# Loops written out, and the feed-forward's normalising, sort, entmax and rank gates rewritten

**Trace summary.** The page is one execution under the profiler, slowest core; times in us unless marked ns, Lnnn a source line. Parts: engine busy times, 40 slices in busy tenths (PEclk is TensorE's granted clock), DMA queues, the critical chain, the costliest instruction groups (busy, mean ns, idle before and its releaser), DMA issues.

```text
span 1229.0 us, 17256 instructions
## 1 busy us (share of the span) xinstructions
PE 1013.1 (82%) x5218; PEld 776.8 (63%) x5218; DVE 858.3 (70%) x2491; ACT 466.9 (38%) x985; POOL 394.2 (32%) x438
## 2 busy tenths in 40 slices
PE   1538864728869999989999996767999989999995
PEld 1315632514649999957677665447999967667664
DVE  4778948487978988966457524876898876547633
ACT  2214445213424555543334232433554553242330
POOL 2603760501765666510000003645676630000000
PEclk9856986565989999989999997997999989999998
DMA  6000000000000000000000000000000000000002
GB/s 211 0 1 1 0 1 0 0 1 0 1 0 1 1 1 1 1 1 1 1 1 1 1 1 1 0 0 1 1 1 2 1 1 1 1 1 1 1 1 69
DMA packets 6330, 9.50 MB, mean 8 GB/s; under 512 B 624, under 2 KB 4720, under 8 KB 6000
## 3 DMA queue, kind: packets, MB, share of 16 engines
q1 hardware_dynamic: 6256, 8.58, 2.2%
HBM read 6.48 MB, written 2.10 MB: 7 GB/s over the span
## 4 chain that ended last, share of the span: by engine, by line
PE 49%; issue 33%; DVE 9%; POOL 4%; ACT 4%; DVEq 0%; POOLq 0%; DMA 0%; ACTq 0%
PE PS L737 21%; PE PS L830 5%; PE PS L864 5%; PE PS L719 2%; PE PS L574 2%; PE PS L794 2%; PE PS L619 1%; PE PS L647 1%; PE PS L818 1%; PE PS L856 1%; PE PS L595 1%; PE PS L819 1%; PE PS L590 1%; DVE stats L1350 1%; DVE X L1347 1%
## 5 line engine op out<-in xcount | busy, mean ns | idle before, releaser
L1617 DVE SCALAR_TENSOR_TENSOR acc<-PS,gate_s,acc 128x192 f32<-128x192 f32 x512 | 188.1, 406 | 6.7 <-PE PS L737 5.0
L1133 ACT ACTIVATE prod<-PS,gate_s 128x192 f32<-128x192 f32 x384 | 140.2, 418 | 123.6 <-PE PS L737 119.2
L737 PE MATMUL PS<-wqkv_h,xt_h 128*128 128x384 f32 x512 | 181.3, 354 | 1.4 <-ACT prod L1133 1.3
L737 PE MATMUL PS<-wqkv_h,xt_l 128*128 128x384 f32 x512 | 173.4, 339 | 0.0
L737 PE MATMUL PS<-wqkv_l,xt_h 128*128 128x384 f32 x512 | 173.1, 338 | 0.0
L1174 ACT ACTIVATE p_t<-PS 128x512 f32<-128x512 f32 (+3 forms) x160 | 84.0, 532 | 203.0 <-PE PS L821 123.0
L1686 DVE TENSOR_TENSOR mx_s<-PS,att_t 128x512 f32<-128x512 f32 x128 | 87.3, 687 | 97.1 <-PE PS L856 83.6
L864 PEld LDWEIGHTS PS<-late,mx_s 128*128 128x128 f32 x1024 | 134.7, 194 | 26.9 <-issue 20.8
L830 PE MATMUL PS<-p_t,qkv 128*65 128x512 f32 (+3 forms) x320 | 143.3, 533 | 0.0
L864 PE MATMUL PS<-late,mx_s 128*128 128x128 f32 x1024 | 138.3, 279 | 1.2 <-DVE X L1694 1.2
L1653 DVE TENSOR_REDUCE row_max<-PS 128x1 f32<-128x512 f32 (+3 forms) x160 | 94.3, 608 | 47.6 <-PE PS L794 34.0
(11 more groups left out here) (256 smaller groups left out, 1953.2 us busy)
## 6 DMA issues: line engine op xcount, KB each, us to landing
out_dram<-X SPq DMA_DIRECT2D x1, 2048.0 KB, 8.7
raw<-wqkv_dram SPq DMA_DIRECT2D x1, 1536.0 KB, 6.5
late<-late_dram SPq DMA_DIRECT2D x1, 1088.0 KB, 8.6
raw<-split_dram SPq DMA_DIRECT2D x1, 896.0 KB, 9.3
early<-early_dram SPq DMA_DIRECT2D x1, 745.5 KB, 4.5
w_gx<-w_in_dram SPq DMA_DIRECT2D x8, 1.0 KB, 3.9
w_ga<-w_a_dram SPq DMA_DIRECT2D x8, 1.0 KB, 2.4
X<-x_dram SPq DMA_DIRECT2D x2, 0.5 KB, 9.8
```

Source lines behind the costliest of these rows:

```text
L737: last = nc.tensor.matmul(bank(4 + g % RING)[:, 0:2 * QKV], x_part[:, par, tok], w_part[:, cols], start=(m == 0), stop=(m == 2))
L1133: nc.scalar.activation(prod[:, t % 2, 2 * m + h, :], bank(4 + g % RING)[:, h * QKV:(h + 1) * QKV], ACT.Copy, scale=gate_s[:, par, t, e:e + ...
L1617: last = v.scalar_tensor_tensor(acc[:, q, h, :], y, weight, acc[:, q, h, :], ALU.mult, ALU.add)
```

**Timings so far.**

| what | value |
|---|---|
| time, median of 3 | 1229.52 us |
| the profiled execution: its own time / its span | 1230.82 us / 1229.0 us |
| TensorE (PE) busy | 1013.1 us, 82% |
| VectorE (DVE) busy | 858.3 us, 70% |
| ScalarE (ACT) busy | 466.9 us, 38% |
| GpSimd (POOL) busy | 394.2 us, 32% |
| mean granted TensorE clock | 0.897 of full speed |
| first feed-forward: step A / B / C / D | from 21 / 57 / 80 / 108 us to 162 us |
| second feed-forward: step A / B / C / D | from 221 / 255 / 278 / 306 us to about 355 us |
| TensorE in step B of the first feed-forward (51 to 80 us) | 0.00 us busy of 29 |

**Task.**

```python
def entmax15(z):                       # over 16 experts
    z = z / 2.0
    z = z - jnp.max(z, axis=-1, keepdims=True)
    zs = -jnp.sort(-z, axis=-1)
    k = jnp.arange(1, z.shape[-1] + 1, dtype=z.dtype)
    mean = jnp.cumsum(zs, axis=-1) / k
    meansq = jnp.cumsum(zs * zs, axis=-1) / k
    ss = k * (meansq - jnp.square(mean))
    delta = (1.0 - ss) / k
    tau = mean - jnp.sqrt(jnp.clip(delta, 0.0))
    support = jnp.sum((tau <= zs).astype(jnp.int32), axis=-1, keepdims=True)
    tau_star = jnp.take_along_axis(tau, support - 1, axis=-1)
    return jnp.square(jnp.clip(z - tau_star, 0.0))

def cp_mumoe(x, gate, Win, Wout):      # ranks R = 64
    xb = jnp.concatenate([x, ones], axis=-1)
    z = jnp.einsum('btd,dr->btr', xb, Win) * gate
    return jnp.einsum('btr,or->bto', z, Wout)

# the feed-forward, on x = layernorm(x)
a = entmax15(layernorm_noaffine(jnp.einsum('btd,de->bte', x, proj)))
h = cp_mumoe(x, jnp.einsum('bte,er->btr', a, C1), Win1, Wout1)     # 128 -> 512
h = jax.nn.gelu(h, approximate=False)
return cp_mumoe(h, jnp.einsum('bte,er->btr', a, C2), Win2, Wout2)  # 512 -> 128
```

**Patch.**

- All `Fori` loops of the touched functions are written out as plain Python loops, in the recurrence and the multi-head stage too; addresses that a register held become constants.
- Step A: VectorE normalises the even chunks (one operation a tile, subtract and multiply together), GpSimd the odd ones. ScalarE copies the logits out of PSUM, once as they are and once negated; VectorE takes the largest eight of each, and the second eight, negated and reversed, are the lower half of the sorted list. The weight splits that VectorE did ahead of the sorts come behind them (`c12` after the third chunk's sort, the others after all).
- Step B: the layer norm of the logits is folded into the entmax (shift by the maximum only, variance from sums, one factor at the end); two squares go to ScalarE; pairs of operations become one.
- Step C: GpSimd makes the high and low part of the gates, so VectorE's subtraction from PSUM goes; the gates have 128 rows with a single weight tile `cc`, so each chunk has two matmuls with 512 columns where it had four.

```diff
             def ffn(s):                                     # GpSimd
-                normalise(s)
+                for c in range(1, CHUNKS, 2):
+                    pool.wait_ge(sem("xt_done", s), free(C0 + c))
+                    own.did(nc.gpsimd.tensor_tensor(xn[:, 1], X[chunk c], mean, ALU.subtract))
+                    own.settle()
+                    nc.gpsimd.tensor_tensor(xn[:, 1], xn[:, 1], rstd, ALU.mult).then_inc(sem("xn_odd", s), 1)
...
-                        for at in (0, 2 * E):
-                            last = nc.gpsimd.tensor_copy(a_s[:, par, :, at:at + E], gate[:, bass.ds(CT * c, CT), :])
-                        last.then_inc(sem("a_ready", s), 1)
+                        own.did(nc.gpsimd.tensor_copy(parts[:, :, :, 0, :].bitcast(F32R), here))
+                        own.settle()
+                        nc.gpsimd.tensor_tensor(parts[:, :, :, 1, :], here, parts[:, :, :, 0, :], ALU.subtract).then_inc(sem("a_ready", s), 1)
...
                     for layer in (1, 0):                    # TensorE
-                        for m, part in enumerate((cc_h, cc_l)):
-                            last = nc.tensor.matmul(bank(2 + 2 * layer + par)[:, :], part[:, 2 * R * layer:2 * R * (layer + 1)], at_r[:, par, :],
-                                                    start=(m == 0), stop=(m == 1))
+                        last = nc.tensor.matmul(bank(2 + 2 * layer + par)[:, :], cc[:, 2 * R * layer:2 * R * (layer + 1)], at_r[:, par, :],
+                                                start=True, stop=True)
...
+                    act.wait_ge(sem("lg_done", s), after(C0 + c))      # ScalarE
+                    nc.scalar.activation(lg[:, CT * c:CT * c + CT, :], logits, ACT.Copy)
+                    nc.scalar.activation(e1[:, CT * c:CT * c + CT, :], logits, ACT.Copy, scale=-1.0).then_inc(sem("lg_copied", s), 1)
...
-                nc.scalar.activation(st_a[:, :], st_a[:, :], ACT.Sqrt).then_inc(sem("ls_ready", s), 1)
+                nc.scalar.activation(e4[:, :, :], lg[:, :, :], ACT.Square).then_inc(sem("lg_squared", s), 1)
+                nc.scalar.activation(e3[:, :, :], srt[:, :, :], ACT.Square).then_inc(sem("srt_squared", s), 1)
...
+                def normal(c):                              # VectorE
+                    for t in range(CT):
+                        last = v.tensor_scalar(xn[:, 0, t, :], X[:, n, :], mean[:, n:n + 1], rstd[:, n:n + 1], ALU.subtract, ALU.mult)
+                def sort(c):
+                    dve.wait_ge(sem("lg_copied", s), after(C0 + c))
+                    for n in range(CT * c, CT * c + CT):
+                        own.did(v.max(srt[:, n, 0:8], lg[:, n, :]))
+                        own.did(v.max(e2[:, n, 0:8], e1[:, n, :]))
+                normal(0)
+                for c in range(CHUNKS):
+                    if c % 2 == 0 and c + 2 < CHUNKS:
+                        normal(c + 2)
+                    sort(c)
...
+                if s == 0:
+                    split_weights()                         # was ahead of the sorts
-                    own.did(v.tensor_copy(lg[chunk c], bank(2 + par)[logits]))
-                    4 x v.max(srt_s, bank(2 + par)); 4 x v.match_replace(rest_s, ...); 4 x v.max(srt_s[8:16], rest_s)
-                    own.did(v.tensor_copy(srt[chunk c], srt_s[:, par]))
...
+                v.scalar_tensor_tensor(srt[:, :, 8:16], e2[:, :, 7::-1], -1.0, top, ALU.mult, ALU.subtract).then_inc(sem("srt_moved", s), 1)
...           step B on VectorE: 29 operations over 128 x 512 before; 19 over 128 x 512 and 2 over half of it after
-                def low_weights(c, par):
-                    v.tensor_tensor(at_r[2 * E:4 * E, par, :], bank(par)[2 * E:4 * E, :], at_r[2 * E:4 * E, par, :].bitcast(F32),
-                                    ALU.subtract).then_inc(sem("at_lo", s), 1)
-                with own.loop(0, CHUNKS // 2 - 1, 2 * CT) as i:
+                for i in range(0, CHUNKS // 2 - 1):
```

More of the change, by code:

```diff
@@ L302, in program @@
         h_l = room_sb("h_l", [P, OC, CHUNK], F32R)
[L303 to L306, removed]
+        a_s = room_sb("a_s", [P, 2, CT, P])
+        at_r = room_sb("at_r", [P, 2, CHUNK], F32R)
+        cc = room_sb("cc", [P, 4 * R], F32R)
         with ExitStack() as shared:
@@ L418, in normalise @@
                 pool.wait_ge(sem("norm_ready", s), REP[s] + 1)
-                with pool.Fori(0, CHUNKS // 2) as i:
+                for i in range(0, CHUNKS // 2):
                     for par in range(2):
@@ L440, in ffn @@
                         pool.wait_ge(sem("at_done", s), free(C0 + c))
-                        for at in (0, 2 * E):
-                            last = nc.gpsimd.tensor_copy(a_s[:, par, :, at:at + E], gate[:, bass.ds(CT * c, CT), :])
-                        last.then_inc(sem("a_ready", s), 1)
-                with pool.Fori(0, CHUNKS) as c:
+                        here = gate[:, CT * c:CT * c + CT, :].unsqueeze(2).broadcast_to([P, CT, 2, E])
+                        parts = a_s[:, par, :, 0:4 * E].rearrange("p t (w m e) -> p t w m e", w=2, m=2)
+                        own.did(nc.gpsimd.tensor_copy(parts[:, :, :, 0, :].bitcast(F32R), here))
+                        own.settle()
+                        nc.gpsimd.tensor_tensor(parts[:, :, :, 1, :], here, parts[:, :, :, 0, :], ALU.subtract).then_inc(sem("a_ready", s), 1)
+                for c in range(0, CHUNKS):
                     for j in range(OC - 1):
@@ L526, in heads @@
                 second_value(0, 0)
-                with pool.Fori(0, ROW_TILES // 2 - 2) as i:
+                for i in range(0, ROW_TILES // 2 - 2):
                     for n in (1, 2):
@@ L558, in chunk_loop @@
                 ahead(0, 0)
-                with pe.Fori(0, pairs - 1) as i:
+                for i in range(0, pairs - 1):
                     for par in range(2):
@@ L596, in project, with to_xt @@
                                      start=True, stop=True).then_inc(sem("u_done", s), 1)
-                chunk_loop(CHUNKS // 2, xn_transposes(s), project)
+                def to_xt(c, par):
+                    pe.wait_ge(sem(("xn_even", "xn_odd")[c % 2], s), C0 // 2 + c // 2 + 1)
+                    pe.wait_ge(sem("xt_copied", s), free(C0 + c))
+                    for t in range(CT):
+                        last = nc.tensor.transpose(bank(par)[:, t * P:(t + 1) * P], xn[:, par, t, :], ident[:, :])
+                    last.then_inc(sem("xt_done", s), 1)
+                chunk_loop(CHUNKS // 2, to_xt, project)
                 def turn_weights(c, par):
                     pe.wait_ge(sem("a_ready", s), after(C0 + c))
-                    pe.wait_ge(sem("at_lo", s), free(C0 + c))
+                    pe.wait_ge(sem("at_copied", s), free(C0 + c))
                     carry_wait(pe)
                     for t in range(CT):
-                        last = nc.tensor.transpose(bank(par)[0:4 * E, t * P:(t + 1) * P], a_s[:, par, t, :], ident[:, :])
+                        last = nc.tensor.transpose(bank(par)[:, t * P:(t + 1) * P], a_s[:, par, t, :], ident[:, :])
                     last.then_inc(sem("at_done", s), 1)
@@ L612, in rank_gates @@
                         ahead(c + 1, 1 - par)
-                    pe.wait_ge(sem("at_lo", s), after(C0 + c))
+                    pe.wait_ge(sem("at_copied", s), after(C0 + c))
                     pe.wait_ge(sem("z1_done", s), free(C0 + c))
@@ L671, in ffn @@
                 down(0, 0, True, False)
-                with pe.Fori(0, CHUNKS // 2 - 1) as i:
+                for i in range(0, CHUNKS // 2 - 1):
                     for n in (1, 2):
@@ L696, in recurrence @@
                 ahead(0, 0)
-                with pe.Fori(0, per_row // 2) as i:
+                for i in range(0, per_row // 2):
                     for par in range(2):
@@ L934, in heads @@
                 attended(0, 0)
-                with pe.Fori(0, ROW_TILES // 2 - 2) as i:
+                for i in range(0, ROW_TILES // 2 - 2):
                     for n in (1, 2):
@@ L964, in _ @@
             for s in (0,):
-                for name in ("xt_copied", "u_copied", "at_copied", "g2_copied"):
+                for name in ("xt_copied", "lg_copied", "u_copied", "at_copied", "g2_copied"):
                     act.sem_inc(sem(name, s), HEAD)
@@ L977, in pair_loop @@
             def pair_loop(pairs, body):
-                with act.Fori(0, pairs) as i:
+                for i in range(0, pairs):
                     for par in range(2):
@@ L1020, in first @@
                         to_xt(c + 1, 1 - par)
+                    act.wait_ge(sem("lg_done", s), after(C0 + c))
+                    logits = bank(2 + par)[:, 0:CT * E].rearrange("p (t e) -> p t e", t=CT)
+                    nc.scalar.activation(lg[:, CT * c:CT * c + CT, :], logits, ACT.Copy)
+                    nc.scalar.activation(e1[:, CT * c:CT * c + CT, :], logits, ACT.Copy, scale=-1.0).then_inc(sem("lg_copied", s), 1)
                     act.wait_ge(sem("u_done", s), after(C0 + c))
@@ L1026, in ffn @@
```

(90 more changed lines are left out.)

51 lines of the change are left out of this document (11 added, 40 removed).

**Effect.** The kernel now needs 3.4% less time.

The changed kernel takes 1187.78 us (median of four runs, 1185.3 to 1188.2) where the kernel before takes 1229.39 us: ratio 0.966, 95% interval 0.9643 to 0.9677, so 41.6 us less. The profiled execution has a span of 1186.2 us (1229.0 before), 42.8 us less.

A forecast was written before the change was run, and what follows sets the result against it. VectorE was taken to set the pace where the change acts, with TensorE at half clock occupied 2.99 us a chunk in step C. 10 + 12 + 13 + 2 - 4 = 33 us saved gives 1196.5; predicted 1196 us, range 1181 to 1212.

The forecast's parts named there:

- the three large terms: Savings forecast over both feed-forwards: 10 us in step B, 12 us in step A, 13 us in step C.
- Entmax: Step B, VectorE: ten fewer operations less two half-sized ones save about 5.2 us a pass, 10 us in both feed-forwards.
- Rank gates: Step C: two matmuls fewer bring a chunk from 2.99 to about 2.0 us, saving 6.5 us a pass, 13 us.
- Sort and normalising: Step A: cheaper sort, first chunk about 2 us earlier; 5 us saved in second feed-forward, 7 us in first.
- The postponed splits: Step A, first feed-forward: splits may still meet GpSimd's, as a 4.30 us copy did, but GpSimd reaches its split sooner.
- Step D and the loops: Step D is bound by VectorE, busy 44.10 of 46 us; writing loops out gives it nothing.
- The clock charge: A shorter step C may leave TensorE at half clock as step D begins: 2 us lost a pass, 4 us.
- Elsewhere: Outside the feed-forwards' steps A to D: 2 us granted as saved.

**Why the prediction was right in size, and which of its steps missed.**

The forecast was 1196 us, a gain of 33; measured were 1187.78 us, a gain of 41.6. The direction and two of the three large terms held. The main cause of the gain is that VectorE and TensorE, each the limit of its step, do fewer operations there: the entmax and the rank gates, 28 of the 42.8 us between the profiled executions; put back one at a time they cost 12.2 and 13.1 us. A second cause, which the forecast put at 2 us, is the written-out loops: without any other edit they made the kernel before 17.5 us faster (10 to 21 by the interval), 7.9 and 2.1 us of it in the two steps A. The parts overlap and do not add up to 41.6.

**Entmax (forecast 10 us, measured 11.8).** The forecast took 5.2 us a pass for ten operations fewer and two half-sized ones more; at 0.69 us an operation its own terms make about 6.2, and 5.9 were measured. Nobody but VectorE works in this step but for short ScalarE functions, so every operation removed is time. 34 VectorE instructions became 26, and 22.7 us became 16.8. With the old entmax put back into the changed kernel the step took 22.68 us again (23.0 with one small operation added) and the kernel 1200.01 us, 12.2 more.

**Rank gates (forecast 13 us, measured 16.3).** The mechanism held, and the term was sized a little short: the forecast let TensorE and VectorE meet at 2.0 us a chunk, and took 6.5 us for seven chunks less 0.99 us each, which is 6.9. VectorE alone paces it, at 1.90 us, and TensorE's clock ceased to matter, since its work on a chunk took 1.70 us even at the half clock (transposes at 252.53 and again at 254.23 us). With the old gates put back, loops written out, a chunk took TensorE 2.99 us again, the step 27.2 and 27.5 us, and the kernel 1200.93 us. Loops written out in the kernel before gave only 0.6 to 0.7 us of it a pass.

**Sort and normalising (forecast 5 us in the second feed-forward and 7 in the first; measured 7.9 and -0.6).** This is the step that failed. It said that VectorE's sort of 2.5 us a chunk sets the pace, and that the first chunk would start 2 us sooner. Three things were wrong with it.
- While TensorE is at the half clock, a chunk costs it 4.27 us, and the sort, at 2.5 or at 0.7 us, waits for it. In the first feed-forward of the changed kernel that lasted until about 43 us of the span, in the kernel before until about 33. That the clock, not the operations, made that step long is shown by a kernel that has the same step A but the old rank gates: there TensorE did 28 matmuls between 36 and 40 us, where the changed kernel did 15, and the step took 34.38 us instead of 38.72. The difference came through GpSimd, which waited for TensorE to free a buffer and in the changed kernel began its last chunk 4.0 us later in the step; only 0.42 us are a larger clearing that it does there.
- The first chunk did not start 2 us sooner. In the second feed-forward TensorE's first transposes came 4.75 us after the norm began, 4.61 before (207.68 from 202.93, and 223.55 from 218.94), and in the first 0.7 us sooner (4.75 after, 5.41 before), because VectorE's four operations, 1.11 us alone, took 2.79 us while GpSimd normalised the next chunk. Later in the step the same four took 3.56 us beside GpSimd, and TensorE, at the full clock, waited 1.62 us for them. So the new division of work costs part of what the cheaper sort gives.
- The postponed splits did meet GpSimd, as was feared. GpSimd did not reach its own split sooner, as was forecast, but 4.0 us later (its long subtraction began at 49.34 us, before at 45.33), and the first of VectorE's splits stood 4.65 us until that subtraction, 6.66 us, was done. The Trainium skill's page "SBUF — State Buffer", in "Who interferes with whom", says that VectorE and GpSimd share a pair of ports, and that of two instructions that both need it, the first holds it to its end while the other engine is blocked; casts and `tensor_scalar` operations of VectorE can be among them. This trace agrees: the cast ended at 56.28 us, 0.28 us behind GpSimd's end.

With the old sort and normalising put back, the kernel took 1192.56 us, 4.8 us more (the intervals of the two ratios just touch), 1.7 and 1.8 us of it in the two steps. So the new division of work is worth about that, not 12 us.

That the second feed-forward's 7.9 us lie near the 5 us forecast for it is luck, for they are there without the new sort: the kernel before with its loops written out, and no other edit, took 28.82 us for that step and 1213.21 us in all, 17.5 less. In it the clock rose 8.4 us after TensorE's first transposes instead of 20.9, and a sort took 2.2 us instead of 2.5 to 2.9. How the 7.9 us divide between clock and loops stays open; the runs bound it. With the old operations and written-out loops the step took 1.8 us longer in another kernel where the clock rose 3.5 us later, and with the loops kept, extra matmuls brought the rise 4.3 us forward and won 1.1 us in the step. Estimated by these two rates, the earlier clock is worth 6 or 3 of the 7.9 us. Why it came earlier with the loops written out is not shown.

**Step D and the loops (forecast 0, less 4 us for the clock; measured 2.8 us gained).** The inference "VectorE is busy 44.10 of 46 us, so writing out loops gives nothing" was wrong. A chunk fell from 5.84 to 5.61 us and the step from 52.8 to 51.4, and with nothing but its loops written out the kernel before had the same 51.4 us. In the timeline, the kernel before and the one after:

```profile
331.72 1.00 DVE L1350 BATCH_NORM_STATS2 stats<-X  x4
332.63 0.74 DVE L1461 CAST h_h<-h_s 128x512 fp32r<-128x512 f32 x2
```

```profile
293.18 0.87 DVE L1369 BATCH_NORM_STATS2 stats<-X 128x6 f32<-128x128 f32 x4
293.96 0.74 DVE L1467 CAST h_h<-h_s 128x512 fp32r<-128x512 f32 x2
```

Four short operations whose addresses a register held took 1.00 us as a row, 0.87 with constants: such seams do not show as idle time. The clock charge did not come: the granted clock is 0.96 of full speed in step D after and 0.97 before. It is the mean clock of the whole kernel that rose, 0.897 to 0.927, with step C at 0.76 instead of 0.50, where it bought nothing because VectorE is the limit.

**Elsewhere (forecast 2 us, measured 4.7).** The recurrence gave 1.2 and the heads 1.7 us, and the written-out loops alone gave 0.6 and 2.2 us there, so the heads' part is theirs. The two expert stages, which the diff leaves alone, differ by 1.0 and 0.8 us; no run isolates that.

**What to carry to other kernels.**

Price a removed operation in the step where its engine is the limit, and check that the limit is not TensorE at its lower clock: there a cheaper sort bought nothing until the clock rose. Sequencer loops over short operations can cost time on an engine that looks fully busy (5.84 against 5.61 us a chunk here), so try writing them out by themselves, before any rewrite of the operations. Read a step whose clock moves from more than one profile. When work moves between VectorE and GpSimd, look for rows whose duration stretches to the end of the other engine's operation.

**What the runs showed of the hardware.**

The granted clock is a step's hidden variable. With nearly the same operations, step A of the first feed-forward took 34.38 to 38.72 us in four kernels. In the second feed-forward the clock rose 6.5 us after TensorE's first transposes in the changed kernel and 20.9 us in the kernel before, with TensorE busy for 6.51 of 6.51 us and for 19.69 of 20.85 us until then. The Trainium skill's page "TensorE: Matmul & The Clock Gate", in "What's actually happening", says that a gate sets the clock by how busy TensorE has been recently. The traces agree as far as the fall goes: after 4.35 us of idling the clock was down again in the run with extra matmuls ahead of the first chunk. A short wait did not always bring it down: the clock fell at 46.7 us in that run, with a wait of 1.63 us at 43.4 us, and stayed full in the changed kernel's second feed-forward with a wait of 1.62 us at 223.5 us. The traces also show that being busy does not bring it back at a fixed time, not even with the same operations: the kernel before and its copy with extra matmuls in the recurrence are alike up to that point, and in the first feed-forward the clock rose 7.9 us after the first transposes in one and 13.2 in the other, with the step 2.5 us longer.

Matmuls added ahead of a step to keep the clock up did nothing here: both attempts left a gap of 4.3 us before the step's own work, and neither moved the time. Whether they would help without the gap was not tried.
